# A two-layer interaction network with a dense tower: context matmuls in row tiles, seven tiles' sums turned early, the last strip's sum over the dims on TensorE

### What is the reference?

```python
B, F, D = (512, 32, 32)                      # rows, fields, dims; 128 maps in each layer
e = stack([tbl_f[ids[:, f]] for f in 32 fields], axis=1)          # [512, 32, 32]
x0 = prev = e
for W in (filter_0, filter_1):
    z = einsum('bhd,bmd->bhmd', x0, prev).reshape(b, h * m, d)
    cur = relu(einsum('bpd,pn->bnd', z, W[0]))
    prev = cur
    outs.append(cur)
z = sum(concatenate(outs, axis=1), axis=-1)                       # over the dims: [512, 256]
h = concatenate([z, dense_ctx], axis=1)                           # [512, 272]
h = maximum(h @ W_top1 + b_top1, 0.0)                             # [512, 512]
h = maximum(h @ W_top2 + b_top2, 0.0)                             # [512, 256]
y = h @ W_top3                                                    # [512, 1]
```

### Which lines change?

The context and its weights are loaded four times, to partitions 0, 32, 64 and 96, so that each of the four context matmuls (16 rows deep) has row groups of its own; the four are issued one behind the other in slot 7 of the last strip, and the matmuls of `pooled[:, 0]` in slots 7, 8, 10 and 12 (before: a pair for three of the four outputs in slots 7, 9 and 11, and the fourth behind the strip). The turn of `pooled1_t` of tiles 0 to 6 moves to slot 2 of the last strip, with a ScalarE copy of those 448 columns, and their matmuls into the first layer (448 columns each) stand behind the strip. The last strip's relu and add is cut in two halves of 256 columns. The last tile's reduce is gone: TensorE adds the four blocks of `acc1` as it turns them, in one accumulation of four matmuls of 64 columns. The last copy and the last four matmuls of the first layer then have 64 columns.

```diff
--- before
+++ after
@@ -51,6 +51,7 @@
 ST = 4
 FAR = 0
 QUAD = 4
+GROUP = P // QUAD
 HALF = 8
 SLOTS = 16
 LEAD = 13
@@ -73,6 +74,8 @@
 TILE_SLOTS = (7, 8, 10, 11)
 FAR_SLOT = 13
 TURN_SLOT = 3
+EARLY_TURN_SLOT = 2
+TOP_SLOTS = (7, 8, 10, 12)
 FAR_HIGH_SLOT = 7
 XS_SLOTS = (1, 5, 9, 15)
 FOUR_SLOT = 11
@@ -132,9 +135,9 @@
         acc1 = sb("acc1", [P, 2, COLS])
         pooled1_t = sb("pooled1_t", [P, TILES, MAPS])
         pooled = sb("pooled", [P, 2, B])
-        ctx_sb = sb("ctx_sb", [CTX, B])
+        ctx_sb = sb("ctx_sb", [P, B])
         wt1 = sb("wt1", [P, 2, N1])
-        wt1_ctx = sb("wt1_ctx", [CTX, N1])
+        wt1_ctx = sb("wt1_ctx", [P, N1])
         wt2 = sb("wt2", [P, M1, N2])
         wt3 = sb("wt3", [P, M2])
         bt1 = sb("bt1", [P, M1])
@@ -151,6 +154,7 @@
         w1_raw = scaled[:, 1].rearrange("p q b n -> p (q b n)")
         far_whole = z[0:3 * FIELDS, FAR, :]
 
+        DONE = (TILES - 1) * ROWS
         last_bank = (UNITS - 1) % VEC_BANKS
         after = [(last_bank + 1 + k) % VEC_BANKS for k in range(VEC_BANKS)]
         ps_h1 = [act_sums[:, 0, 0:B], act_sums[:, 1, 0:B], ps0[:, 0:B], ps_four[:, 0:B]]
@@ -201,7 +205,7 @@
         y_stored = sem("y_stored")
 
         W0_DMAS = 2 * SHIFTS // ST + 1
-        TOP_DMAS = 7
+        TOP_DMAS = 5 + 2 * M1
         FOUR_DMAS = SHIFTS // ST
         SHIFT_DMAS = SHIFTS // ST + FAR_ROWS // FIELDS
         STORE_DMAS = FOLD + 1
@@ -333,9 +337,11 @@
             for i in range(W1_PARTS):
                 sp.dma_start(w1_raw[:, i * PART:(i + 1) * PART].rearrange("p (h n) -> p h n", n=MAPS),
                              w1_v[:, i * per:(i + 1) * per, :]).then_inc(w1_in[i], DMA)
-            sp.dma_start(ctx_sb[:], dense_t).then_inc(top_in, DMA)
+            for m in range(M1):
+                rows = slice(m * GROUP, m * GROUP + CTX)
+                sp.dma_start(ctx_sb[rows], dense_t).then_inc(top_in, DMA)
+                sp.dma_start(wt1_ctx[rows], w_top1[2 * P:2 * P + CTX]).then_inc(top_in, DMA)
             sp.dma_start(wt1[:], w_top1[0:2 * P].rearrange("(k p) n -> p k n", p=P)).then_inc(top_in, DMA)
-            sp.dma_start(wt1_ctx[:], w_top1[2 * P:2 * P + CTX]).then_inc(top_in, DMA)
             sp.dma_start(wt2[:], w_top2.rearrange("(k p) n -> p k n", p=P)).then_inc(top_in, DMA)
             with nc.allow_non_contiguous_dma(reason="a few hundred bias and column words"):
                 sp.dma_start(wt3[:], w_top3.rearrange("(k p) o -> p (k o)", p=P)).then_inc(top_in, DMA)
@@ -441,6 +447,9 @@
                         copy_four(1)
                     if slot == FOUR_SLOT and a + 3 < STRIPS:
                         copy_four(a + 3)
+                    if a == STRIPS - 1 and slot == EARLY_TURN_SLOT:
+                        act.wait_ge(pooled1_turned, 1)
+                        nc.scalar.copy(pooled[:, 1, 0:DONE], ps_four[:, 0:DONE]).then_inc(pooled1_ready, 1)
                     if slot == (FAR_SLOT if a >= 0 else FIRST_FAR_SLOT) and a + 2 < STRIPS:
                         take_cur0(a + 2)
 
@@ -476,8 +485,8 @@
             for a in range(-1, STRIPS):
                 step(a)
 
-            act.wait_ge(pooled1_turned, TILES)
-            nc.scalar.copy(pooled[:, 1, :], ps_pooled[:, 0:B]).then_inc(pooled1_ready, 1)
+            act.wait_ge(pooled1_turned, 2)
+            nc.scalar.copy(pooled[:, 1, DONE:B], ps_pooled[:, 0:B - DONE]).then_inc(pooled1_ready, 1)
             act.wait_ge(top_in, TOP_DMAS * DMA)
             for m in range(M1):
                 act.wait_ge(h1_sum, m + 1)
@@ -546,6 +555,15 @@
                 nc.vector.tensor_reduce(out=pooled1_t[:, t, :],
                                         in_=acc1[:, t % 2].rearrange("p (e n) -> p n e", n=MAPS),
                                         op=ALU.add, axis=mybir.AxisListType.X).then_inc(pooled1_t_ready, 1)
+
+            def add1_half(half):
+                c = STRIPS - 1
+                dve.wait_ge(chained, 2 * STTS * c + STTS * (half + 1))
+                into = acc1[:, (TILES - 1) % 2, half * 2 * MAPS:(half + 1) * 2 * MAPS]
+                dve.wait_ge(acc1_done, c + half)
+                nc.vector.scalar_tensor_tensor(
+                    out=into, in0=cur1[:, c % 2, 2 * half:2 * half + 2].rearrange("p e n -> p (e n)"), scalar=0.0,
+                    in1=into, op0=ALU.max, op1=ALU.add).then_inc(acc1_done, 1)
 
             def add1(c):
                 dve.wait_ge(chained, 2 * STTS * (c + 1))
@@ -589,8 +607,10 @@
                             add(acc0, acc0_done, a + 2, ps0[:])
                     if m == 3 and a >= 1 and (a + 2) % PER_TILE == 0:
                         sum_dims0((a + 2) // PER_TILE - 1)
-                    if m == 5 and a >= 1:
+                    if m == (5 if a < STRIPS - 1 else 2) and a >= 1:
                         add1(a - 1)
+                    if m == 5 and a == STRIPS - 1:
+                        add1_half(0)
                     if m == 7 and a >= 1 and a % PER_TILE == 0:
                         sum_dims1(a // PER_TILE - 1)
 
@@ -621,8 +641,7 @@
             for a in range(-1, STRIPS):
                 step(a)
 
-            add1(STRIPS - 1)
-            sum_dims1(TILES - 1)
+            add1_half(1)
 
 
         @block.tensor
@@ -668,11 +687,18 @@
                     pe.wait_ge(chained, 2 * QUAD * g + 2 * (QUAD - 1) + blk + 1)
                 quad(vec_sums[:, i % VEC_BANKS, :], c, e, QUAD + q).then_inc(vec_sums_ready, 1)
 
-            def top_early(m):
-
-                cols = slice(m * P, (m + 1) * P)
-                nc.tensor.matmul(ps_h1[m], wt1_ctx[:, cols], ctx_sb[:], start=True, stop=False)
-                nc.tensor.matmul(ps_h1[m], wt1[:, 0, cols], pooled[:, 0, :], start=False, stop=False)
+            def top_contexts():
+
+                for m in range(M1):
+                    rows, cols = slice(m * GROUP, m * GROUP + CTX), slice(m * P, (m + 1) * P)
+                    nc.tensor.matmul(ps_h1[m], wt1_ctx[rows, cols], ctx_sb[rows], start=True, stop=False)
+
+            def top_pooled0(m):
+                nc.tensor.matmul(ps_h1[m], wt1[:, 0, m * P:(m + 1) * P], pooled[:, 0, :], start=False, stop=False)
+
+            def top_pooled1(m, first, last):
+                return nc.tensor.matmul(ps_h1[m][:, first:last], wt1[:, 1, m * P:(m + 1) * P], pooled[:, 1, first:last],
+                                        start=False, stop=last == B)
 
             def step(a):
                 turn = turned_in(a)
@@ -693,15 +719,22 @@
                             layer1(a + 2, tile_slots.index(slot))
                         if slot == (FAR_SLOT if a >= 0 else FIRST_FAR_SLOT):
                             layer1_far(a + 2)
-                    if a == STRIPS - 1 and slot in (7, 9, 11):
-                        m = (slot - 7) // 2
-                        if m == 0:
-                            pe.wait_ge(top_in, TOP_DMAS * DMA)
-                            pe.wait_ge(pooled0_ready, TILES)
-                            pe.wait_ge(acc0_done, STRIPS)
-                        if m < ACT_BANKS:
-                            pe.wait_ge(act_scaled, UNITS - ACT_BANKS + m + 1)
-                        top_early(m)
+                    if a == STRIPS - 1 and slot == EARLY_TURN_SLOT:
+                        pe.wait_ge(same_row_in, DMA)
+                        pe.wait_ge(pooled1_t_ready, TILES - 1)
+                        for t in range(TILES - 1):
+                            one = nc.tensor.matmul(ps_four[:, t * ROWS:(t + 1) * ROWS], pooled1_t[:, t, :],
+                                                   same_row_sb[:], start=True, stop=True)
+                        one.then_inc(pooled1_turned, 1)
+                    if a == STRIPS - 1 and slot == TOP_SLOTS[0]:
+                        pe.wait_ge(top_in, TOP_DMAS * DMA)
+                        pe.wait_ge(pooled0_ready, TILES)
+                        pe.wait_ge(pooled1_ready, 1)
+                        pe.wait_ge(acc0_done, STRIPS)
+                        pe.wait_ge(act_scaled, UNITS)
+                        top_contexts()
+                    if a == STRIPS - 1 and slot in TOP_SLOTS:
+                        top_pooled0(TOP_SLOTS.index(slot))
 
             def freed(unit):
 
@@ -723,19 +756,19 @@
             for a in range(-1, STRIPS):
                 step(a)
 
+            for m in range(M1):
+                top_pooled1(m, 0, DONE)
             pe.wait_ge(chained, freed(UNITS - VEC_BANKS))
-            top_early(M1 - 1)
-            pe.wait_ge(chained, freed(UNITS - VEC_BANKS + 1))
-            pe.wait_ge(same_row_in, DMA)
-            for t in range(TILES):
-
-                pe.wait_ge(pooled1_t_ready, t + 1)
-                nc.tensor.matmul(ps_pooled[:, t * ROWS:(t + 1) * ROWS], pooled1_t[:, t, :], same_row_sb[:],
-                                 start=True, stop=True).then_inc(pooled1_turned, 1)
-            pe.wait_ge(pooled1_ready, 1)
+            for e in range(BLOCKS):
+
+                pe.wait_ge(acc1_done, STRIPS + e // 2)
```

(8 more changed lines are left out.)

### What did one profiled run look like?

One profiled execution on the slowest core, in us unless ns is written; L12 is line 12 of the kernel. 1 busy time (PEld: TensorE's weight loads), 2 busy tenths in 40 slices (PEclk: granted clock), 3 DMA queues, 4 the chain that ended last, 5 costly groups with the idle time before them and its releaser, 6 DMA issues.

```text
span 892.7 us, 13315 instructions
## 1 busy us (share of the span) xinstructions
PE 857.3 (96%) x3468; PEld 647.4 (73%) x3468; DVE 750.6 (84%) x2296; ACT 658.2 (74%) x2199; POOL 722.9 (81%) x452
## 2 busy tenths in 40 slices
PE   0699999999999999999999999999999999999998
PEld 0267777777777777777777777777777777777863
DVE  0457899898988999988999999888988989889882
ACT  2188777787877788777877787777787878777832
POOL 6789888988888888888888888888877777777750
PEclk9999999999999999999999999999999999999999
DMA  7660732015330541207330343306320152200000
GB/s 187 150 155 4 156 71 65 10 29 131 72 71 3 117 92 40 53 4 157 71 70 4 70 95 66 71 4 155 72 60 10 24 131 68 69 1 1 1 1 0
DMA packets 41329, 58.32 MB, mean 65 GB/s; under 512 B 22052, under 2 KB 29572, under 8 KB 37157
## 3 DMA queue, kind: packets, MB, share of 16 engines
q1 hardware_dynamic: 36677, 54.88, 26.7%
q0 software_dynamic: 4096, 2.11, 1.8%
q10 hardware_dynamic: 480, 0.49, 0.2%
HBM read 54.29 MB, written 3.15 MB: 64 GB/s over the span
## 4 chain that ended last, share of the span: by engine, by line
PE 94%; POOL 2%; DMA 1%; DVE 1%; ACT 1%; issue 1%; ACTq 0%; SPq 0%
PE vec_sums L652 13%; PE vec_sums L653 13%; PE act_sums L652 13%; PE vec_sums L654 13%; PE act_sums L654 13%; PE act_sums L653 13%; PE ps L642 12%; POOL emb L244 2%; PE ps L646 1%; PE vec_sums L742 1%; DMA x_shift<-x_rows 1%; DVE cur L569 1%; ACT scaled L409 0%; PE ps L635 0%; DMA emb<-table,ids_sb 0%
## 5 line engine op out<-in xcount | busy, mean ns | idle before, releaser
L409 ACT ACTIVATE scaled<-act_sums,xs 128x128 f32<-128x128 f32 x2048 | 585.0, 369 | 170.8 <-PE act_sums L654 170.1
L569 DVE SCALAR_TENSOR_TENSOR cur<-vec_sums,xs,cur 128x128 f32<-128x128 f32 x1920 | 523.1, 342 | 38.5 <-PE vec_sums L654 37.1
L256 POOL TENSOR_TENSOR scaled<-scaled 128x1024 f32<-128x1024 f32 x192 | 461.0, 2401 | 94.6 <-ACT scaled L409 89.4
L652 PE MATMUL vec_sums<-w_lo,cur_hi 128*128 128x512 f32 x512 | 250.7, 490 | 0.4 <-DVE cur L569 0.4
L652 PE MATMUL act_sums<-w_lo,cur_hi 128*128 128x512 f32 x512 | 201.5, 394 | 2.9 <-DVE cur_lo L525 1.5
L653 PE MATMUL vec_sums<-w_hi,cur_hi 128*128 128x512 f32 x512 | 200.3, 391 | 0.0
L654 PE MATMUL vec_sums<-w_hi,cur_lo 128*128 128x512 f32 x512 | 200.1, 391 | 0.0
L654 PE MATMUL act_sums<-w_hi,cur_lo 128*128 128x512 f32 x512 | 199.8, 390 | 0.0
L653 PE MATMUL act_sums<-w_hi,cur_hi 128*128 128x512 f32 x512 | 199.5, 390 | 0.0
L244 POOL DMA_INDIRECT emb<-table,ids_sb x128 | 124.0, 969 | 34.7 <-issue 25.6
L642 PE MATMUL ps<-z,w 128*128 128x512 f32 x256 | 130.4, 592 | 0.9 <-DVE z L512 0.9
(11 more groups left out here) (65 smaller groups left out, 310.4 us busy)
## 6 DMA issues: line engine op xcount, KB each, us to landing
x_shift<-x_rows SPq DMA_DIRECT2D x128, 256.0 KB, 4.9
x_four<-x_rows SPq DMA_DIRECT2D x124, 64.0 KB, 2.0
x_shift<-x_rows SPq DMA_DIRECT2D x93, 64.0 KB, 5.2
x_rows<-xt SPq DMA_DIRECT2D x21, 128.0 KB, 2.2
emb<-table,ids_sb POOLq DMA_INDIRECT x128, 2.4
scaled<-w SPq DMA_DIRECT2D x4, 512.0 KB, 6.4
wt<-W_top SPq DMA_DIRECT2D x2, 512.0 KB, 6.2
x_rows<-xt SPq DMA_DIRECT2D x3, 96.0 KB, 2.0
```

What stands on the lines that cost most here:

```text
L256: nc.gpsimd.tensor_tensor(total, total, halves[:, n], ALU.add).then_inc(part_added, 1)
L409: last = nc.scalar.activation(scaled[:, p % 2, q, e % 2, i * MAPS:(i + 1) * MAPS], act_sums[:, j % ACT_BANKS, i * MAPS:(i + 1) * MAPS], AC ...
L569: nc.vector.scalar_tensor_tensor(out=cur1[:, c % 2, e, :], in0=vec_sums[:, unit % VEC_BANKS, i * MAPS:(i + 1) * MAPS], scalar=factor(c, QU ...
L652: nc.tensor.matmul(bank, hi, w1_lo[:, maps], start=True, stop=False)
```

### How long did it take before?

| | us |
|---|---|
| median of 3 runs | 894.68 (894.07 to 896.2) |
| the profiled execution's own time | 894.5 |
| its span | 892.7 |
| TensorE busy | 857.3 (96%) |
| VectorE busy | 750.6 (84%) |
| ScalarE busy | 658.2 (74%) |
| GpSimd busy | 722.9 (81%) |

### What was predicted before the run?

TensorE bounds the loop over strips; from the last strip's slot 3 TensorE and VectorE share the limit. Tail gain 3.3 less strip loss 1.9 gives net 1.4 us, so 893.3 us, range 891.8 to 895.0.

### What happened to the run time?

Run time stayed within half a per cent, down by 0.41%.

| | before | after |
|---|---|---|
| median | 895.83 us, 6 runs (894.07 to 896.2) | 891.38 us, 6 runs (891.1 to 891.64) |
| profiled execution's own time | 894.5 us | 891.34 us |
| its span | 892.7 us | 889.5 us |
| TensorE busy | 857.3 us | 854.1 us |
| VectorE busy | 750.6 us | 749.0 us |

The ratio is 0.9959 with a 95% interval of 0.9949 to 0.997: the changed kernel is 0.3 to 0.5% faster. The two profiled executions, both at full TensorE clock throughout their work, differ by 3.2 us. The kernel before spreads over 2 us and the changed one over 0.5 us.

A forecast was written before the change was run, and what follows sets the result against it.

The forecast's parts named there:

- the balance: Last strip and tower: tail gain 3.3 us less strip loss 1.9 us, net 1.4 us; faster by over 0.3% given 0.14.
- the loss in the strip: End of the last strip: the last chained sum should move about 1.9 us later.
- the gain in the tail: From the last chained sum to layer two's start: 6.6 us before, 3.3 us after, gain 3.3 us.
- The cost inside the strip: TensorE in the last strip: turn, contexts and four pooled matmuls take 8.4 us against 6.4 before.
- partial overlap: The four context matmuls in the last strip: each is two passes, so together they take 2.4 us.
- two bounds: The four contexts: 3.6 us one behind the other, about 1.3 us if the four row groups ran together.
- block sums queued behind the 448-column matmuls: Tail, TensorE: the four block sums take up to 1.5 us, queued behind 3.0 us of matmuls over 448 columns.
- The way before: Kernel before, last chained sum to layer two: add 0.70, reduce 1.03, turn 0.4, copy 0.59, four matmuls 3.7: 6.6 us.
- The six more loads at the start: Kernel start: six more small loads lie under the gathers; above 897.4 us only if they also delay the first strip.

### Why the time fell by more than predicted

The main cause is the shorter way from the last strip's sum to the tower's second layer: 6.46 us before, 2.80 after, 3.66 us saved, of which 0.12 is lost to a later end of the strip. That is 3.5 us at the start of the second layer and 3.2 us of the span (892.7 to 889.5); from the second layer to the copy of the output it takes the same (8.87 and 8.95 us). Runs at full clock compared with each other differ by 3.0 us (894.23 and 891.20 us, means of 27 and 11). The measured ratio of 0.9959 is 3.7 us; by the times of the runs, the part beyond that comes from runs of the kernel before in which the TensorE clock fell for a few us.

- **The direction and the place of the gain were right, the balance was not.** The forecast had a shorter tail paid for by a later end of the strip, with 893.3 us as the likeliest time and 1.4 us of gain. It came out at 891.38, below the range's lower end of 891.8, and faster by over 0.3%, to which it had given 0.14. Of the 2.1 us between the forecast's net 1.4 and the trace's 3.5, 1.8 are the loss in the strip (1.9 forecast, 0.12 measured) and 0.4 the gain in the tail (3.3 forecast, 3.66 measured). The clock was not in the sum.
- **The cost inside the strip was the step that failed.** The forecast had 8.4 us of TensorE work for the turn, the contexts and the pooled matmuls, against 6.4 before, and so a last chained sum 1.9 us later. The trace has 6.2: the turn 1.5 (not 1.8), the contexts 1.08 (not 2.4), the pooled matmuls 1.06 and three of 0.86 (not four of 1.05). The last quad came 0.05 us earlier and the last add 0.12 us later.
- **The contexts run fully at once.** The forecast expected partial overlap because each is two passes. Their first passes start within 0.02 us of each other, and so do their second passes; with all four on one row group they took 3.63 us instead of 1.08, and the last quad, the last add and the second layer all came 2.55 us later. The forecast's two bounds, 3.6 us one behind the other and 1.3 together, were near, although it gave no source for them; its 2.4 between them was not. So the row tiles are what keeps the strip from paying for the moved work. The Trainium skill, "TensorEngine Tiling (Array Packing)", Tiling Modes, Key Properties, says that different tiles can load weights and multiply in parallel; the trace agrees, with 1.08 us for four against 3.63.
- **The pooled matmuls got cheaper by their place.** Before, each followed a context. Its weight load started 0.76 us behind the end of the load before it; behind a quad the load starts while the quad still runs. Weight loads in the kernel before, then in the changed one (timeline, in brackets the idle time ahead):

```profile
868.69 0.30 PEld L675 LDWEIGHTS ps<-pooled,wt 128*128 128x128 f32 x2 [0.76 <-issue]
```

```profile
863.56 0.30 PEld L697 LDWEIGHTS act_sums<-pooled,wt 128*128 128x128 f32 x2 [0.76 <-issue]
...
864.99 0.42 PEld L697 LDWEIGHTS act_sums<-pooled,wt 128*128 128x128 f32 x2
```

  The one that still follows a context costs 1.06 us, the other three 0.86. The Trainium skill, "TensorEngine Tiling (Array Packing)", Tiling Modes, Key Properties, says that a change of the tiling mode drains TensorE; the 0.2 us more behind a context is in line with it, but no run separates a drain from the weight load's late start.
- **The tail gave 3.7 us where 3.3 was forecast.** From the last add's start to ScalarE's copy it took 1.18 us (half add and block sums on TensorE), where the full add, reduce and turn took 2.28; then 0.26 instead of 0.64 for the copy, and 1.36 for one short matmul and a relu instead of 3.54 for four matmuls of 512 columns. That is 2.80 where the forecast had 3.3: it had up to 1.5 us behind the half add for block sums queued behind the 448-column matmuls, and they took 0.76. The way before it put at 6.6 us, while the terms it listed add up to 6.4; it measured 6.46.
- **Taken apart by what was put back:** with the turn of seven tiles back behind the strip, the last add comes 1.58 us earlier but the way to the second layer grows by 2.55 at equal clock: moving it is worth 1.0 us net. With the last reduce back on VectorE the second layer starts 0.91 us later. These two, 2.55 and 0.91, are 3.46 of the 3.66 us; if they simply add up, 0.20 is left for the halved last add (0.42 instead of 0.69 us), which no run put back. With the contexts on one row group the second layer starts 2.55 later. With the row tiles alone in the kernel before, the last add comes 1.19 earlier and the time does not fall (895.71 us, ratio 1.0002): the clock was below full in all 12 runs, and in the profiled one that cost 2.47 us.
- **The clock was left out.** In 24 of 51 runs of the kernel before the mean granted clock was 0.998 instead of 1.0 (about 3.4 us at half clock) and the time 1.5 to 1.8 us longer; in none of 11 of the changed kernel. Where it was profiled it fell to 0.5, that is 1.2 GHz, in the tail, where TensorE had waited: with the row tiles alone 1.05 us and then 2.07, in the midst of which the clock fell; with the turn put back three times 0.5 to 0.7 us; with the reduce put back 1.45 us, and there the clock fell 1.9 us later. The Trainium skill, "TensorE: Matmul & The Clock Gate", Part 1, The HAM clock gate, has such a gate with two levels set by how busy TensorE has been; the rows agree on the levels, 1.00 and 0.50. The fall in the kernel before was in no profiled execution. Why the changed kernel is spared stays open: with all four contexts on one row group its tail is the same, and 7 of 12 runs still were below 1.0, though on another chip than the changed kernel's five later runs.
- **The six more loads at the start are not clearly seen.** ScalarE's last quad matmul starts at 855.99 and 856.26 us in two profiled executions of the kernel before, and at 855.89 to 856.88 (mean 856.4) in six of kernels with the loads. Among the six most of that scatter is already there when the first gathered rows reach TensorE (25.1 to 25.8 us). A cost of 0.3 us is not ruled out; it would be part of what lies between the 3.5 us won behind that matmul and the 3.0 us of the times.

### What carries over to other kernels?

In a tail bound by dependences, make the last step narrow: do everything that earlier tiles allow before the end (here 448 of 512 columns), so that the reduce, the copy and the matmuls on the last path have 64 columns. Of several small-contraction matmuls that would cost room before the end, all but the first are nearly free if each has its own row group and they are issued together (each also had its own PSUM bank here; no run varied that). A full-height matmul was 0.2 us cheaper behind another one than behind a small one. When an end of a kernel is tuned, read the granted clock of each run before believing a difference of a few tenths of a per cent: an earlier end of one engine can open a gap that costs it back.

### What did the hardware show beyond that?

Four float32 matmuls of 16 rows by 512 columns in four row groups took 1.08 us together, one alone in the kernel before 1.05: the other three cost 0.03 us. With the row tiles alone, TensorE's clock fell within a wait of 2.07 us that followed one of 1.05, and stayed at half for about 6.8 us, in the last 4.5 of which TensorE was fully busy; with the turn put back, the clock fell with no wait longer than 0.7 us, for about 3.4 us. The first two matmuls of 512 columns then took 3.78 and 3.61 us where they take 1.98 at full clock; 1.6 us is also what the second layer lost with the reduce put back (8.74 us against 7.10). One such fall is 0.2% of a kernel of 890 us.
